# A fused two-layer transformer kernel: attention values weighed in four column tiles, the down product computed transposed and turned back

## The chip, the cores and the metric

The kernel runs on one core of one Trainium2 chip. The metric is the device time of one execution in microseconds (us), lower is better. The engines are named as in the profile: PE is TensorE (its weight loads are listed as PEld), DVE is VectorE, ACT is ScalarE, POOL is GpSimd, SP is SyncE, which only issues transfers here. All data is fp32, apart from a small mask product in bf16.

## The reference

32 sequences of 164 tokens (36 image patches, embedded by a product with a 768x192 matrix, and 128 text tokens), 192 features each, go through two layers:

```python
h = concat([patches @ W.T + b + pos, txt], axis=1)                 # 32 x 164 x 192
h = h + attn0(norm(h)) @ Wo.T          # 6 heads of 32, an added row-constant score, softmax
h = h + gelu(norm(h) @ in_w.T + in_b) @ out_w                       # 192 -> 768 -> 192
h = h + (attn1(norm(h)) @ w_proj + b_proj)      # 12 heads of 16, causal softmax
h = h + moe(norm(h))                   # 8 experts, top 2, capacity; 192 -> 768 -> 192
```

`norm` subtracts the mean of a row and divides by its standard deviation. In both attentions the values are weighed by the softmax (`attn @ v`) and then projected. The change touches the weighing of both attentions, the input of both projections, the second product of the feed-forward network (768 to 192, called the down product here), and the order of some VectorE and ScalarE work.

## The kernel before

**Tiling.** The 164 tokens of a sequence are two tiles of 82 rows (`HT`). The residual stream `h` stays in on-chip memory, 64 tiles of 82x192. An fp32 matmul stands twice in the trace (two passes over its columns), a transpose once.

**Stages.** The first block of the program handles one sequence per round `i` of a loop (`batch_loop`; rounds 4 to 29 are a hardware loop, the rest is unrolled), and four sequences are under way at once. In round `i` the engines do, for sequence `i`, attention 0 and its projection (`runs(i, 0)`); for `i - 1` the feed-forward network (`runs(i, 1)`); for `i - 2` queries, keys, scores and softmax of attention 1 (`runs(i, 2)`); for `i - 3` the rest of attention 1, the projection and the router logits (`runs(i, 3)`); and the first norm and the queries, keys and values of `i + 1` (`runs(i, -1)`). A second block then scatters tokens to the experts, runs them, and gathers; the change doesn't touch it.

**What sets the order.** Each engine runs a list of instructions in the order in which the code of its `body` is written. Nothing is reordered by a scheduler; engines meet at semaphores. The eight PSUM banks are shared by a table, `USES` (a row is name, lag in rounds, bank, in PE's order). `free(name)` makes PE wait until the previous user of a bank has been copied out (its semaphore `..._taken`); `need` makes DVE or ACT wait until PE has filled a bank (`..._in_psum`); `have` makes PE wait until a copy was made. Bank 3 is used in a round by the transposed probabilities of attention 1 and 0 and last by `v1`; bank 4 likewise, last by `x3T`. So PE's first transposes of a round (`probs1(0)` and `probs1(1)`, line 844) wait for DVE's `v1` copy (line 1240) and `x3T` copy (line 1247) of the round before.

**The steps around the change**, with the profile's lines:

- `weigh0` (856) and `weigh1` (870, 875): the transposed product of values and softmax, `out[32 features, 164 tokens]`, with 32-column weights placed in three column groups of the array at a time. Six heads (or six pairs of heads) give two blocks of 96 rows: `att0` and `att1` are 96 x 2 x 164. Line 856 has 4 groups of three matmuls of 164 columns; line 870 has 4 such groups, line 875 has 4 groups of three of 82 columns.
- `project` (883): four matmuls from `att`, 96 rows deep, 192 columns each, into `proj0` or `proj1`.
- the down product (966): for each of two tiles 6 matmuls of 192 columns, weights `hid` (128x82), into `ffn`. DVE adds it to `h` (`add_rows`, 1062).
- After each sublayer DVE makes the statistics of the next norm (`norm_stats` 1040, `norm_var` 1046 and 1049), POOL raises the variance to -0.5 (`inv_std`, 644), DVE applies it (`norm_apply`, 1055), and PE transposes it (`turn`, 721).
- Attention scores: PE fills three banks (`scores0` 794, `scores1_early` 806 and 809, `scores1_late` 818 and 822); DVE takes row maxima (`top0` 1070, `top1` 1083), ACT the exponentials with their sums (`exps0` 1291, `exps1` 1301), DVE inverts the sums (1088, 1093), DVE and POOL multiply (1098; 652, 657), PE transposes (`probs0` 831, `probs1` 844), ACT and DVE copy the result out of PSUM (1275, 1109).
- ACT's order in a round: copy `probs1T_0`, `exps0(0)`, copies `probs1T_2`, `probs1T_4`, `exps0(1)`, five copies (`x2T`, `x1T`, `att1`, `probs0T_0`, `probs0T_1`), `exps1(0)`, six GELUs (1334), `exps1(1)`, copy `x4T`, `exps1(2)`, `q0` (1345), `v0`. It loads a function table before and after the GELUs.
- PE's order near the change: product up (729, 736), `proj1` (883), `scores1_late(0)`, `weigh0`, down product, `proj0` (883), `turn x4T`, `scores1_late(1)`.

## Time and profile before

Three runs took 1644.08, 1648.54 and 1649.66 us (median 1648.54). The profiled execution took 1645.41 us, and its trace spans 1643.6 us.

| engine | busy us | share of span |
|---|---|---|
| PE | 1547.8 | 94% |
| PEld | 1351.9 | 82% |
| ACT | 870.9 | 53% |
| DVE | 868.6 | 53% |
| POOL | 775.3 | 47% |

How to read it: the shares are means over the whole program. The first block fills the first 1060 us or so, of which the stretch from 106 to 985 us is the steady loop; what is worth something there is read from the order in time within one round. The rows below are therefore mostly rows of one round, from 527.29 us to 557.65 us, given engine by engine: start in us, duration in us, engine, line, operation, output<-input, shapes, number of instructions merged into the row, and in brackets the idle time ahead of it with what ended it.

### The profile page before, as it was taken

To read this page: it belongs to the slowest core of one execution; us is meant where nothing else is said; L and a number is where in the kernel's file an instruction comes from. 1 tells how busy PE (TensorE), PEld (TensorE's weight loads), DVE (VectorE), ACT (ScalarE), POOL (GpSimd) and SP (SyncE) were. 2 spreads that over 40 slices of the span, in tenths; PEclk is the share of its full clock that TensorE was granted. 3 is DMA by queue.
4 is the path that set the end of the run, shared out by engine and by line. 5 is a ranking of instruction groups with operands and counts; after the bars stand their busy time and mean duration, and the time that the engine had idled before them with its cause. 6 is when DMAs were issued, how large, how long until landed. Compare 5 with 4: busy or idle time off the path is not lost. (4 is left out here: it accounts for less than half of the span.)

```text
span 1643.6 us, 39931 instructions
## 1 busy us (share of the span) xinstructions
PE 1547.8 (94%) x14640; PEld 1351.9 (82%) x14640; DVE 868.6 (53%) x2546; ACT 870.9 (53%) x3307; POOL 775.3 (47%) x692
## 2 busy tenths in 40 slices
PE   7799999999999999999999997779788999999996
PEld 6678888888888888888888886668778999999996
DVE  2377787777777777777777867543120212210101
ACT  1367677677677677677676773412222232233332
POOL 0134434444343433434444442505676877876456
PEclk9689999999999999999999997769898999999998
DMA  9995000000000000000000000264232333333322
GB/s 254 174 206 173 1 0 0 0 0 0 0 0 0 0 0 0 0 0 0 0 0 0 0 2 1 56 183 129 66 72 69 94 73 79 88 78 82 88 49 42
DMA packets 102296, 84.67 MB, mean 52 GB/s; under 512 B 33775, under 2 KB 96197, under 8 KB 102244
## 3 DMA queue, kind: packets, MB, share of 16 engines
q1 hardware_dynamic: 62668, 58.34, 14.5%
q0 software_dynamic: 33024, 16.67, 5.5%
q10 hardware_dynamic: 6552, 8.95, 1.7%
q8 instruction: 34, 0.56, 0.1%
q14 instruction: 18, 0.15, 0.0%
HBM read 39.92 MB, written 42.95 MB: 50 GB/s over the span
## 5 line engine op out<-in xcount | busy, mean ns | idle before, releaser
L1301 ACT ACTIVATE arena<-bank,arena 82x82 f32<-82x82 f32 (+1 forms) x768 | 263.7, 359 | 117.2 <-DVE arena L1083 117.2
L657 POOL TENSOR_TENSOR arena<-arena 82x492 f32<-82x492 f32 x180 | 178.4, 1004 | 241.2 <-DVE arena L1093 241.2
L1509 PE MATMUL bank<-arena 128*104 128x192 f32 x1536 | 265.2, 330 | 0.0
L1509 PEld LDWEIGHTS bank<-arena 128*104 128x104 f32 x1536 | 245.4, 170 | 15.8 <-issue 15.8
L1275 ACT ACTIVATE arena<-bank 82x492 f32<-82x492 f32 (+1 forms) x318 | 151.0, 525 | 178.3 <-PE bank L844 107.2
L1489 PE MATMUL bank<-arena 128*128 128x208 f32 (+1 forms) x1536 | 235.7, 354 | 0.0
L1489 PEld LDWEIGHTS bank<-arena 128*128 128x128 f32 (+1 forms) x1536 | 204.0, 193 | 17.0 <-issue 16.6
L644 POOL TENSOR_TENSOR arena<-arena,con 82x2 f32<-82x2 f32 x128 | 89.1, 696 | 258.2 <-DVE arena L1049 258.2
L544 POOL DMA_INDIRECT slots_in<-arena,to_slot_g x128 | 181.0, 1414 | 50.9 <-issue 49.9
L1426 POOL DMA_INDIRECT arena<-slots_out,from_slot_g x112 | 164.5, 1469 | 40.7 <-issue 37.9
L1553 DVE SCALAR_TENSOR_TENSOR arena<-arena,h 82x192 f32<-82x192 f32 x56 | 19.8, 412 | 281.0 <-DMA arena<-slots_out,from_slot_g 281.0
L652 POOL TENSOR_TENSOR arena<-arena 82x492 f32<-82x492 f32 x64 | 92.6, 1463 | 155.7 <-DVE arena L1088 155.7
L1590 ACT ACTIVATE arena<-bank 128x416 f32<-128x416 f32 (+1 forms) x256 | 89.5, 437 | 130.3 <-PE bank L1489 130.3
L1301 ACT ACTIVATION_READ_ACCUMULATOR arena<-bank,arena 82x1 f32 x768 | 155.6, 203 | 0.0
L729 PE MATMUL bank<-arena 128*96 128x164 f32 (+1 forms) x896 | 154.7, 314 | 0.0
L1291 ACT ACTIVATE arena<-bank,arena 82x164 f32<-82x164 f32 x384 | 144.7, 392 | 8.3 <-DVE arena L1070 8.3
L1083 DVE TENSOR_REDUCE arena<-bank 82x2 f32<-82x328 f32 (+1 forms) x288 | 125.0, 487 | 44.4 <-PE bank L809 41.2
L966 PE MATMUL bank<-arena 128*82 128x192 f32 x768 | 132.7, 330 | 3.3 <-ACT arena L1334 3.0
L729 PEld LDWEIGHTS bank<-arena 128*96 128x96 f32 (+1 forms) x896 | 131.7, 182 | 1.1 <-issue 0.5
L966 PEld LDWEIGHTS bank<-arena 128*82 128x82 f32 x768 | 115.2, 153 | 20.4 <-issue 9.2
L1608 ACT ACTIVATE arena<-bank 104x384 f32<-104x384 f32 x56 | 27.4, 490 | 171.7 <-PE bank L1509 171.7
L844 PE MATMUL bank<-con,arena 82*82 82x82 f32 x1152 | 106.9, 244 | 7.5 <-DVE arena L1109 7.2
(127 smaller groups left out, 2574.0 us busy)
## 6 DMA issues: line engine op xcount, KB each, us to landing
slots_in<-arena SPq DMA_DIRECT2D x1, 10088.0 KB, 65.7
arena<-slots_in SPq DMA_DIRECT2D x64, 157.6 KB
slots_out<-arena SPq DMA_DIRECT2D x1, 9984.0 KB, 92.1
slots_out<-arena ACTq DMA_DIRECT2D x56, 156.0 KB
arena<-in_wi SPq DMA_DIRECT2D x16, 384.0 KB, 5.9
arena<-in_wo_moe SPq DMA_DIRECT2D x8, 576.0 KB, 8.0
out<-arena SPq DMA_DIRECT2D x14, 240.0 KB
arena<-in_patchesT SPq DMA_DIRECT2D x2, 1296.0 KB, 11.2
```

The costliest lines, as they stand in the source:

```text
L544: nc.gpsimd.indirect_dma_start(out=slots_in, out_offset=bass.IndirectOffsetOnAxis(ap=to_slot_g[:, n:n + 1], axis=0), in_=xg[:, n % GT, :], ...
L657: op = P.tensor_tensor(rows, rows, inv, ALU.mult)
L729: mm(b[0:wide, m * T:(m + 1) * T], w[:, 1 - half, col + m * wide:col + (m + 1) * wide], xT[:, 1 - half, :], start=(m == 0), stop=False)
L844: op = tr(b[0:HT, j * HT:(j + 1) * HT], src, ident[0:HT, 0:HT])
L966: op = mm(b[0:HT, t * D:(t + 1) * D], hid[:, m, t * HT:(t + 1) * HT], ffn_out_s[:, m, :], start=(m == 0), stop=(m == FM - 1))
L1083: V.tensor_reduce(o, s, AX.X, ALU.max, negate=True).then_inc(nmax1_made[g], 1)
L1275: A(dst, src, ACT.Copy).then_inc(taken[name], 1)
L1291: op = A(p0[:, t, hd, :], bank[r][0:HT, m * T:(m + 1) * T], ACT.Exp, bias=nmax0[:, t, hd:hd + 1], accum_out=sum0[:, t, hd:hd + 1])
L1301: op = A(dst[:, hd, :], bank[r][0:HT, n * w:(n + 1) * w], ACT.Exp, bias=nmax1[:, t, hd:hd + 1], accum_out=sum1[:, t, hd:hd + 1])
L1426: P.indirect_dma_start(out=yg[:, n, :], out_offset=None, in_=slots_out, in_offset=bass.IndirectOffsetOnAxis(ap=from_slot_g[:, n:n + 1], ax ...
L1489: return mm(hid_banks[b][:, k * SLOTS:(k + 1) * SLOTS], wi_s[e][rows, c, m * 128:(m + 1) * 128], xinT[e % 2][rows, c, :], start=start, sto ...
L1509: op = mm(y_banks[e % 2][0:CT, t * D:(t + 1) * D], hidT[e % 2][:, m, t * CT:(t + 1) * CT], wo_moe_s[e][:, m, :], start=(m == 0), stop=(m = ...
```

## The change

- **Weighing in four column tiles.** `weigh0` puts heads 0 to 3 in four column groups at once (8 matmuls, line 863 of the changed kernel), and heads 4 and 5 with their two halves of the keys in one group of four (4 matmuls, line 867), so that two partial sums of each of these heads stand in different rows. `weigh1` does the same with head pairs (lines 880, 887, 891, 894). `att0` and `att1` become 128 x 2 x 164. The rows of `wo` and `w_proj` that belong to the last two heads (128 to 191) are loaded twice (`load_halves`), into rows 0 to 63 and 64 to 127, so that the projection, now 128 rows deep, adds the partial sums. That is three transfers for each of the two matrices where there was one.
- **The down product turned.** It is computed as `ffnT` (features x tokens): 6 matmuls with 128-column weights and, for the last 64 features, 6 with 64-column weights in two column groups, 164 columns each. ACT copies `ffnT` out (128x328) after `exps1(1)`. After `proj0` PE turns it back with two transposes and two matmuls against a stacked 64-column identity, which also adds the two partial sums. `ffn` moves from bank 6 to bank 4, and `ffnT` takes bank 6.
- **Order.** DVE makes `top1(2)` and `norm_apply(2)` ahead of the statistics of norm 1, and `norm_apply(1)` moves behind the `k0` copy. `invert0(0)` moves ahead of `top0(1)`. The copy of `probs1T_5` moves from DVE to ACT, ahead of `exps0(1)`. `weigh1` waits for `probs1T_3` and `probs1T_5` only after its first 8 matmuls, and the down product for `hid_b` after three.

```diff
-        + [("scores1_1", 2, 0), ("att0", 0, 5), ("ffn", 1, 6), ("proj0", 0, 7), ("x4T", 3, 5)]
+        + [("scores1_1", 2, 0), ("att0", 0, 5), ("ffnT", 1, 6), ("proj0", 0, 7), ("ffn", 1, 4), ("x4T", 3, 5)]
...
+            def load_halves(dst, src):
+
+                load(dst[:, 0, :], src[0:128, :], weights_in)
+                for p0 in (0, 64):
+                    load(dst[p0:p0 + 64, 1, :], src[128:D, :], weights_in)
...
                 def weigh0():
 
                     b = free("att0")
-                    for m in range(2):
-                        have(pe, f"probs0T_{m}", at)
-                        have(pe, f"probs0T_{2 + m}", at)
-                        for kt in range(2):
-                            for r in range(3):
-                                hd = 3 * m + r
-                                op = mm(b[32 * r:32 * r + 32, m * T:(m + 1) * T], v0[:, kt, 32 * hd:32 * hd + 32],
-                                        p0T[:, kt, hd, :], start=(kt == 0), stop=(kt == 1))
+                    for u in range(4):
+                        have(pe, f"probs0T_{u}", at)
+                    for kt in range(2):
+                        for r in range(4):
+                            mm(b[32 * r:32 * r + 32, 0:T], v0[:, kt, 32 * r:32 * r + 32],
+                               p0T[:, kt, r, :], start=(kt == 0), stop=(kt == 1))
+                    for r in range(4):
+                        hd, kt = 4 + r % 2, r // 2
+                        op = mm(b[32 * r:32 * r + 32, T:2 * T], v0[:, kt, 32 * hd:32 * hd + 32],
+                                p0T[:, kt, hd, :], start=True, stop=True)
...
-                    for m in range(2):
-                        for u in ((0, 2, 3), (1, 4, 5))[m]:
-                            have(pe, f"probs1T_{u}", at)
...
+                    for u in (0, 1, 2, 4):
+                        have(pe, f"probs1T_{u}", at)
+                    for odd in range(2):
+                        for r in range(4):
+                            hd = 2 * r + odd
+                            mm(b[32 * r:32 * r + 32, 0:T], v1[:, 0, hd, :], p1aT[:, hd, :],
+                               start=(odd == 0), stop=False)
+                    for u in (3, 5):
+                        have(pe, f"probs1T_{u}", at)
...
                 if runs(i, 1):
-                    b = free("ffn")
+                    b = free("ffnT")
                     have(pe, "hid_a", at)
-                    have(pe, "hid_b", at)
-                    for t in range(2):
-                        for m in range(FM):
-                            op = mm(b[0:HT, t * D:(t + 1) * D], hid[:, m, t * HT:(t + 1) * HT],
-                                    ffn_out_s[:, m, :], start=(m == 0), stop=(m == FM - 1))
-                    op.then_inc(full["ffn"], 1)
+                    for m in range(FM):
+                        if m == 3:
+                            have(pe, "hid_b", at)
+                        mm(b[:, 0:T], ffn_out_s[:, m, 0:128], hid[:, m, :], start=(m == 0), stop=False)
+                    for m in range(3):
+                        for half in range(2):
+                            op = mm(b[64 * half:64 * half + 64, T:2 * T], ffn_out_s[:, m + 3 * half, 128:D],
+                                    hid[:, m + 3 * half, :], start=False, stop=(m == 2))
+                    op.then_inc(full["ffnT"], 1)
                 if runs(i, 0):
                     have(pe, "att0", at)
                     project("proj0", att0, wo_s)
+                if runs(i, 1):
+                    have(pe, "ffnT", at)
+                    b = free("ffn")
+                    for t in range(2):
+                        tr(b[0:HT, t * D:t * D + 128], ffT[:, t * HT:(t + 1) * HT], ident)
+                        op = mm(b[0:HT, t * D + 128:(t + 1) * D], ffT[:, T + t * HT:T + (t + 1) * HT], stacked,
+                                start=True, stop=True)
+                    op.then_inc(full["ffn"], 1)
...
                 if runs(i, 0):
+                    invert0(0, at)
                     top0(1, at)
-                if runs(i, 3):
-                    take_probs("probs1T_5", p1T_unit(5), probs_bank("probs1T_5"), at)
-                if runs(i, 0):
-                    invert0(0, at)
+                if runs(i, 0):
                     over_sum0(0, at)
...
                 if runs(i, 0):
                     add_rows("proj0", i, at)
-                    norm_stats(1, i, stats_made[1])
-                    norm_var(1, stats_made[1], at(1), at(1))
                 if runs(i, 2):
                     top1(2, at)
                 if runs(i, 1):
                     norm_apply(2, i - 1, at(0))
                 if runs(i, 0):
-                    norm_apply(1, i, at(1))
+                    norm_stats(1, i, stats_made[1])
+                    norm_var(1, stats_made[1], at(1), at(1))
                 if runs(i, -1):
                     need(dve, "k0", at)
                     take_k0(bank_of("k0"))
+                if runs(i, 0):
+                    norm_apply(1, i, at(1))
...
+                    take("probs1T_5", p1T_unit(5), probs_bank("probs1T_5"), at)
                 if runs(i, 0):
                     exps0(1, at)
...
+                if runs(i, 1):
+                    take("ffnT", ffT, bank_of("ffnT")[:, 0:2 * T], at)
                 if runs(i, 3):
                     take("x4T", x4T.rearrange("p c t -> p (c t)"), bank_of("x4T")[:, 0:2 * T], at)
```

TensorE, in the loop, from the down product to the transpose of `x4T`. Before (line 966 is the down product, 883 is `proj0`, 721 is `turn`):

```order
L966 MATMUL bank<-arena 82x192 [waits hid_b_taken,hid_a_taken]
L966 MATMUL bank<-arena 82x192 x11
L883 MATMUL bank<-arena 82x192 [waits hid_b_taken,att0_taken]
L883 MATMUL bank<-arena 82x192 x3
L721 MATMUL bank<-con,arena 128x82 [waits att0_taken,x4_made]
L721 MATMUL bank<-con,arena 128x82 x3
```

TensorE at the same place in the changed kernel (985 and 988 are the down product, 902 is `proj0`, 998 and 999 turn it back, 730 is `turn`):

```order
L985 MATMUL bank<-arena 128x164 [waits hid_a_taken]
L985 MATMUL bank<-arena 128x164 x2
L985 MATMUL bank<-arena 128x164 [waits hid_b_taken]
L985 MATMUL bank<-arena 128x164 x2
L988 MATMUL bank<-arena 64x164 x6
L902 MATMUL bank<-arena 82x192 [waits hid_b_taken,att0_taken]
L902 MATMUL bank<-arena 82x192 x3
L998 MATMUL bank<-con,arena 82x128 [waits probs0T_3_taken,ffnT_taken]
L999 MATMUL bank<-con,arena 82x64
L998 MATMUL bank<-con,arena 82x128
L999 MATMUL bank<-con,arena 82x64
L730 MATMUL bank<-con,arena 128x82 [waits att0_taken,x4_made]
```

Where 12 matmuls stood ahead of `proj0`, 12 others stand, and four more instructions behind `proj0` wait for ACT's copy of `ffnT`.

VectorE, in the loop, from the statistics of norm 1 to the copy of `k0`. Before (1040 to 1049 are the statistics, 1083 is `top1(2)`, 1055 is `norm_apply`, 1132 is `k0`; `rstd3` and `rstd2` are norms 2 and 1 of the code):

```order
L1040 BN_STATS arena<-h 82x6 [waits proj0_taken,consts_in]
L1040 ISA
L1040 BN_STATS arena<-h 82x6
L1046 BN_AGGR arena<-arena 82x2 [waits stats2_made,consts_in]
L1046 BN_AGGR arena<-arena 82x2
L1049 TENSOR_SCALAR arena<-arena 82x2 [waits mv2_made]
L1083 TENSOR_REDUCE arena<-bank 82x2 [waits scores1_2_in_psum] x3
L1055 TENSOR_SCALAR arena<-h,arena 82x192 [waits rstd3_made]
L1055 TENSOR_SCALAR arena<-h,arena 82x192
L1055 TENSOR_SCALAR arena<-h,arena 82x192 [waits rstd2_made]
L1055 TENSOR_SCALAR arena<-h,arena 82x192
L1132 TENSOR_TENSOR arena<-bank,arena 96x328 [waits k0_in_psum]
```

VectorE at the same place in the changed kernel (1113 is `top1(2)`, 1085 is `norm_apply`, 1070 to 1079 are the statistics, 1162 is `k0`, 1269 is `v1`):

```order
L1113 TENSOR_REDUCE arena<-bank 82x2 [waits scores1_2_in_psum,proj0_taken,consts_in]
L1113 TENSOR_REDUCE arena<-bank 82x2 [waits scores1_2_in_psum] x2
L1085 TENSOR_SCALAR arena<-h,arena 82x192 [waits rstd3_made]
L1085 TENSOR_SCALAR arena<-h,arena 82x192
L1070 BN_STATS arena<-h 82x6
...
L1070 BN_STATS arena<-h 82x6
L1076 BN_AGGR arena<-arena 82x2 [waits stats2_made,consts_in]
...
L1079 TENSOR_SCALAR arena<-arena 82x2 [waits mv2_made]
L1162 TENSOR_TENSOR arena<-bank,arena 96x328 [waits k0_in_psum]
L1085 TENSOR_SCALAR arena<-h,arena 82x192 [waits rstd2_made]
L1085 TENSOR_SCALAR arena<-h,arena 82x192
L1269 TENSOR_TENSOR arena<-bank,arena 82x12x2x16 [waits v1_in_psum]
```

The statistics of norm 1 stand between the two applications now, and the wait for `rstd2` stands behind `k0` and ahead of `v1`.

ScalarE, in the loop, ahead of `exps0(1)` in the changed kernel (1304 is a copy, 1320 is `exps0`; before, the row of `probs1T_5` is missing here and stands on VectorE):

```order
L1304 ACTIVATE arena<-bank 82x6x82 [waits probs1T_2_in_psum]
L1304 ACTIVATE arena<-bank 82x6x82 [waits probs1T_4_in_psum]
L1304 ACTIVATE arena<-bank 82x492 [waits probs1T_5_in_psum]
L1320 ACTIVATE arena<-bank,arena 82x164 [waits nmax0_1_made]
L1320 ACTIVATE arena<-bank,arena 82x164
```

ACT now waits for one more bank of PE ahead of its second set of exponentials.

## Rows read from the trace of the kernel before

**Rows 1.** The table of waits, TensorE, 200 to 1000 us: total, times, longest

```profile
PE bank L721 <- DVE arena L1055: 1.4, 1, 1.4
```

**Rows 2.** Windows: start:end, length, busy of PE, PEld, DVE, ACT, POOL, PE clock, DMA

```profile
400.00:600.00 200.00, 199.11 (x2277) 169.36 (x2275) 150.41 (x435) 146.05 (x596) 81.28 (x87) 1.00 0.00 0
970.00:1000.00 30.00, 28.50 (x314) 23.73 (x312) 21.46 (x60) 21.19 (x89) 12.29 (x14) 0.97 0.00 1
```

**Rows 3.** Timeline of TensorE: proj1, weigh0, down product, proj0; first and last weigh0

```profile
105.94 1.31 PE L856 MATMUL bank<-arena 82*32 82x164 f32 x24
...
527.29 1.53 PE L883 MATMUL bank<-arena 96*82 96x192 f32 x8
...
529.81 1.31 PE L856 MATMUL bank<-arena 82*32 82x164 f32 x24
531.13 4.10 PE L966 MATMUL bank<-arena 128*82 128x192 f32 x24
535.07 1.47 PE L883 MATMUL bank<-arena 96*82 96x192 f32 x8
...
557.65 1.53 PE L883 MATMUL bank<-arena 96*82 96x192 f32 x8
...
985.02 1.31 PE L856 MATMUL bank<-arena 82*32 82x164 f32 x24
```

**Rows 4.** Timeline of TensorE, the round's start: probs1, weigh1, product up

```profile
543.67 1.05 PE L844 MATMUL bank<-con,arena 82*82 82x82 f32 x12
...
549.80 0.77 PE L870 MATMUL bank<-arena 82*32 82x164 f32 x12
550.39 0.46 PE L875 MATMUL bank<-arena 82*32 82x82 f32 x12
...
554.81 1.88 PE L729 MATMUL bank<-arena 128*128 128x164 f32 x12
```

**Rows 5.** Timeline of VectorE, one round

```profile
529.06 0.55 DVE L1062 TENSOR_TENSOR h<-bank,h 82x384 f32 x1 [0.97 <-PE bank L883]
529.72 0.62 DVE L1040 BATCH_NORM_STATS2 arena<-h 82x6 f32 x2
...
531.69 0.67 DVE L1055 TENSOR_SCALAR arena<-h,arena 82x192 f32 x2 [0.81 <-POOL arena L644]
532.28 1.30 DVE L1083 TENSOR_REDUCE arena<-bank 82x2 f32<-82x328 f32 x3
...
535.39 0.55 DVE L1062 TENSOR_TENSOR h<-bank,h 82x384 f32 x1
...
537.17 0.55 DVE L1062 TENSOR_TENSOR h<-bank,h 82x384 f32 x1
...
540.13 1.60 DVE L1055 TENSOR_SCALAR arena<-h,arena 82x192 f32 x4
...
542.06 0.54 DVE L1240 TENSOR_TENSOR arena<-bank,arena 82x384 f32<-82x384 f32 x1
...
543.75 1.31 DVE L1070 TENSOR_REDUCE arena<-bank 82x2 f32<-82x328 f32 x3 [0.44 <-PE bank L794]
...
546.62 1.02 DVE L1166 SCALAR_TENSOR_TENSOR arena<-bank,con,arena 96x328 f32<-96x328 f32 x2 [0.24 <-PE bank L736]
...
547.97 0.66 DVE L1109 COPY arena<-bank 82x492 f32<-82x492 f32 x1
```

**Rows 6.** Timeline of ScalarE, one round

```profile
532.80 0.39 ACT L1301 ACTIVATE arena<-bank,arena 82x164 f32<-82x164 f32 x1 [0.51 <-DVE arena L1083]
...
536.86 0.44 ACT L1275 ACTIVATE arena<-bank 128x328 f32<-128x328 f32 x1 [1.70 <-PE bank L721]
...
544.33 0.58 ACT L1275 ACTIVATE arena<-bank 82x492 f32<-82x492 f32 x1 [1.83 <-PE bank L844]
...
549.35 0.38 ACT L1291 ACTIVATE arena<-bank,arena 82x164 f32<-82x164 f32 x1
...
551.58 2.04 ACT L1275 ACTIVATE arena<-bank 128x328 f32<-128x328 f32 x5
```

46 lines of the change are left out of this document (26 added, 20 removed).

## The prediction

> **What bounds the kernel now.** I read the table of waits for TensorE first. Between 200 and 1000 us it waits for another engine once, for 1.4 us [rows 1], and it is busy 199.11 of 200 us at full clock [rows 2]. So in the loop PE's own list of work is the bound. A round is 557.65 - 527.29 = 30.36 us, from `proj1` to `proj1`, and between the first and last undisturbed `weigh0` there are (985.02 - 105.94) / 30.36 = 29 rounds [rows 3]. VectorE and ScalarE are busy 75% and 73% of the time [rows 2], but their timelines show that they mostly follow PE closely. The reader should see there which work of theirs lies between two waits of PE: that is the second limit, and it decides once PE gets shorter.
>
> **PE's work, part by part.** All by rows of one round.
>
> The down product takes 535.07 - 531.13 = 3.94 us up to `proj0` [rows 3]. The new one has the form of the product up in length: 6 matmuls of 164 columns with full weights, then 12 records that run in pairs. The product up takes 557.65 - 554.81 = 2.84 us [rows 3, 4]. That saves 1.10 us. The new one pairs column halves where the product up pairs row halves; if that pairing failed, the 6 unpaired matmuls would cost as much again as the first 6, 1.88 us, and nothing would be saved. I take 2.84.
>
> Turning back is two transposes of 128 columns and two matmuls of 64 (four records). 12 transposes of 82 take 1.05 us [rows 4], 0.09 each, so six records take about 0.56 us. Bounds 0.4 and 0.8.
>
> `weigh0`: 1.31 us for four groups [rows 3]; a group's 2 x 164 columns take 0.27 at 2.4 GHz (by the clock of rows 2), so three groups take 1.04 and 0.27 goes. `weigh1`: groups of 164 columns go from 4 to 3 and groups of 82 from 4 to 2 + 1; 0.27 + 0.14 = 0.41 goes. The lower bound is nothing saved at all, if four weight loads per group cost what the columns save: the load rate with four groups is not in this trace. The 82-column row, 12 records in 0.46 us [rows 4], is the nearest.
>
> The Trainium skill ("TensorE: Matmul & The Clock Gate", section "Wait — 56ns, not 53.3ns?") puts a floor of about 25 ns between the starts of two matmuls, however short. By it, as an estimate, the 24 records of 82 columns in the new `weigh1` would take 0.6 us in place of 0.41, and the saving there would be 0.2 us smaller. Twelve records in 0.46 us neither break nor prove this.
>
> The projection keeps four matmuls of 192 columns; it is 128 rows deep in place of 96, and depth does not show in the rows. PE's list thus gets shorter by 1.10 + 0.27 + 0.41 - 0.56 = 1.22 us, to 29.14 us. If that were all, 29 rounds would give 35 us.
>
> The four extra transfers of weights belong to the start and come ahead of work that other loads hold up too. I take 0, with 1 us as the upper bound. Filling and draining rounds get a shorter product and a longer chain through the extra copy; I take 0, with +-3 us.
>
> **The chain that takes over.** I follow what PE waits for in the changed order, from the start of `proj1`, and take each step's length from the rows.
>
> 1. `proj1` to the first exponential of `exps1(1)`: DVE adds, makes norm 4's statistics, waits for POOL, applies, and takes maxima. 532.80 - 527.29 = 5.51 us [rows 3, 6]. Nothing in it changes.
> 2. Six exponentials: 551.58 - 549.35 = 2.23 [rows 6].
> 3. ACT copies `ffnT`, a 128x328 copy: 0.44 [rows 6], with the hop 0.5. Until now PE was already at `x4T` and ACT had nothing to do here but wait 1.70 us.
> 4. PE turns back, DVE sees it. Six transposes until ACT reads them: 544.33 - 543.67 = 0.66 [rows 4, 6]; an add into `h` starts 0.24 later than the modelled end of the matmul (527.29 + 1.53 against 529.06) [rows 3, 5]. 0.9. PE has meanwhile finished `proj0`, which waits for the `att0` copy behind the maxima (532.28 + 1.30 + 0.4, about 534.0, plus 1.3 for the product [rows 3, 5]), so it comes to the turn at 535.3 and waits until 535.5. The 1.1 us saved on the down product end in these two waits.
> 5. DVE: `ffn` added, statistics of norm 3, to the next add: 537.17 - 535.39 = 1.78 [rows 5].
> 6. `proj0` added: 529.72 - 529.06 = 0.66 [rows 5].
> 7. `top1(2)`: 1.22 (1.30 less 0.08 of overlap) [rows 5].
> 8. `norm_apply(2)`: 532.28 - 531.69 = 0.59 [rows 5].
> 9. Statistics of norm 2, POOL's power, until the next application can start: 531.69 - 529.72 = 1.97 [rows 5]. `k0` hides in it. Before, the maxima and another application hid POOL's part; now 0.4 us of it is bare.
> 10. `norm_apply(1)`: 0.7, between 0.59 and the 0.8 that two of the four at 540.13 took [rows 5].
> 11. `v1`, `x3T`, a reciprocal, the logits and the loop's turn, up to `top0(0)`: 543.75 - 542.06 = 1.69, of which 0.44 was idle [rows 5]; with something for the turn 1.4.
> 12. `top0(0)` to the copy of `probs1T_3`: 547.97 - 543.75 = 4.22, less 0.24 idle, plus 0.66 for the copy and 0.05 for the hop: 4.69 [rows 5].
> 13. PE makes `probs1T_5` (it waited for that copy, bank 4), ACT copies it: 0.66 + 0.5 = 1.15 [rows 4, 6]. This copy was DVE's, behind the maxima; on ACT it stands ahead of `exps0(1)`.
> 14. `exps0(1)` and five copies: 2.23 + 2.04 = 4.27 [rows 6].
> 15. PE's last six transposes, `probs0(3)`: half of 1.05, 0.5 [rows 4].
> 16. The product up, to `proj1`: 2.84.
>
> The sum is 30.91 us. The same walk gives the start of `v1` at about 543.5 us, 1.4 later than in the trace (542.06) [rows 5]. PE needs it copied, 0.54 later, for bank 3, and began `probs1(0)` at 543.67: so its slack was about 1.1 us, and it now waits about 0.4. DVE works from there without a pause, so the lateness is carried to step 13. The cycle closes with everything moved alike, so it repeats.
>
> The period of the loop is the longer of the two, 30.91 against PE's 29.14. That is 0.55 us above the 30.36 before, and 29 rounds give +16 us. From the profiled execution's 1645.4 us I come to 1661 us. The median of the runs shown, 1648.5, is 3 us above that execution; I don't add this, and let the range hold it. Bounds of the steps: down to 30.5 if the hops, the turn and step 10 are all at their lower ends, up to 31.3 if at their upper ends: 1649 to 1673.
>
> **The rivals.**
>
> *PE's saving comes through (faster).* The mechanism is that the chain above is shorter than PE's list somewhere, because two of its links don't touch: the place is DVE's stretch from the `ffn` add to the `probs1T_3` copy, some 13 us, into which `norm_apply(1)`'s wait for POOL was moved. The price: every 0.1 us less per round is 2.9 us. It decides at 0.55 us: from there on the kernel is faster, and the full 1.77 would give 1645.4 - 35 = 1610. For it: DVE idles 25% of the time, PE's list really is 1.2 us shorter, and DVE has one copy less. Against it: DVE's idle time lies ahead of step 5, where it must wait for ACT and PE, not in the stretch. A likely value for this case is half of the full gain, 1628.
>
> *The two cancel.* The period stays within 0.17 us of 30.36, because the lateness of `v1` stays inside PE's slack of 1.1 us. 1645 to 1649.
>
> *The clock falls.* The waits of PE add up to 30.9 - 29.1 = 1.8 us a round, 6% of it. Between 970 and 1000 us PE was busy 95% and the granted clock was 0.97 of 2.4 GHz, where it had been 1.00 [rows 2]. About a third of the cycle is PE's own work (steps 4, 13, 15, 16 and the `proj1` of step 1). If short drops to 1.2 GHz hit it as in that window, 3% of 10 us, 0.3 us a round, adds 9 us: 1670; drops that come more often would give 1680.
>
> *The change doesn't do what it says:* column groups don't overlap in fours or pairs. PE's list would then be 30.4 or longer, close to the chain; 1665.
>
> The Trainium skill ("TensorEngine Tiling (Array Packing)", section "PSUM Bottleneck") warns that tiling speeds up the products, not the emptying of PSUM, and that the copies can become the bound. This is the direction of my forecast, and the trace agrees so far: ACT has 0.44 us more to copy ahead of PE's next step. By that rule alone the loop would stay near 30.4 to 30.9.
>
> **How the numbers follow.** Chain as read, 0.52; the clock or the missing overlap on top of it, 0.13; cancel, 0.13; PE's saving comes through in part or whole, 0.22. About 0.3% (5 us) is what a measurement of this kernel can tell from no change. Faster 0.22, same 0.14, slower 0.64. The likeliest case's own range is 1649 to 1673. To hold 8 in 10 I go down to 1630, into the faster case, and up to 1678.
>
> **What would show it.** Right: weigh0 to weigh0 about 30.9 us in the middle of the loop; PE waits ahead of the turning-back transposes for ACT, ahead of `probs1(0)` for DVE's `v1` (about 0.4 us) and ahead of `probs1(5)` for DVE's copy; PE's busy time is lower by about 20 to 35 us while the span grows; the two down product rows together near 2.8 us. DVE waits about 1 us ahead of the `ffn` add and 0.4 us ahead of `norm_apply(1)`. Wrong: a period under 30.2 us; no wait at `probs1(0)`, which would mean that steps 5 to 10 are shorter than read; or a down product above 3.5 us, which would mean that the pairs don't overlap.

## The result and the profile after

The changed kernel took 1683.38 us (median of 4 runs, 1680.75 to 1687.96) against 1646.31 for the kernel before in runs beside it: a ratio of 1.0227, 95% interval 1.0201 to 1.0252. It is slower by 37 us. The forecast was slower, by 16 us, with 1678 as the end of the range: the sign came, the size did not. The profiled execution took 1684.51 us and spans 1682.7, which is 39.1 us more than the span before. From the third to the last `weigh0` it is 1022.09 - 106.09 = 916.0 us against 879.1 [rows 3], so 36.9 of the 39.1 lie in the loop:

```profile
106.09 0.76 PE L863 MATMUL bank<-arena 82*32 82x164 f32 x16
...
1022.09 0.76 PE L863 MATMUL bank<-arena 82*32 82x164 f32 x16
```

The third `weigh0` starts 0.15 us later than before (105.94), so the extra transfers of weights cost next to nothing. The other 2 us come behind the loop.

The page and the windows of the changed kernel first (busy us and share; then start:end, length, busy of PE, PEld, DVE, ACT, POOL, PE clock, DMA):

```profile
PE 1538.9 (91%) x14832; PEld 1318.7 (78%) x14832; DVE 862.0 (51%) x2514; ACT 897.1 (53%) x3371; POOL 762.6 (45%) x692
```

```profile
400.00:600.00 200.00, 188.67 (x2226) 154.70 (x2223) 146.77 (x415) 143.77 (x581) 76.98 (x84) 0.98 0.00 0
520.00:530.00 10.00, 9.11 (x89) 7.35 (x88) 7.16 (x22) 4.79 (x22) 3.37 (x4) 1.00 0.00 0
530.00:540.00 10.00, 9.79 (x129) 8.54 (x130) 7.53 (x19) 6.37 (x27) 3.81 (x4) 0.83 0.00 0
```

PE is busy 188.67 of 200 us where it was 199.11 [rows 2]. It also did less: 9 us less in the whole span (1538.9 against 1547.8), where 20 to 35 less were forecast; at the lower clock the same work counts as more busy time. And its clock is 0.98 in the loop, where it was 1.00. The second and third windows show how: a stretch of 10 us at 0.83 between stretches at 1.00.

TensorE in the middle of the loop of the changed kernel (start, duration, line, shapes, number, idle time ahead with its releaser). The first two rows are a round that holds the slow stretch, and the rest is a round without one:

```profile
515.58 0.76 PE L863 MATMUL bank<-arena 82*32 82x164 f32 x16
...
548.16 0.77 PE L863 MATMUL bank<-arena 82*32 82x164 f32 x16
...
576.98 1.53 PE L902 MATMUL bank<-arena 128*82 128x192 f32 x8
...
579.51 0.76 PE L863 MATMUL bank<-arena 82*32 82x164 f32 x16
...
580.48 1.95 PE L985 MATMUL bank<-arena 128*128 128x164 f32 x12
582.36 1.06 PE L988 MATMUL bank<-arena 128*64 128x164 f32 x12
583.73 1.53 PE L902 MATMUL bank<-arena 128*82 128x192 f32 x8 [0.31 <-DVE arena L1242]
585.24 0.31 PE L998 MATMUL bank<-con,arena 128*82 128x128 f32 x1
...
585.75 0.46 PE L730 MATMUL bank<-con,arena 82*128 82x82 f32 x4
...
591.88 0.72 PE L1040 MATMUL bank<-arena 128*82 128x8 f32 x8 [0.36 <-ACT arena L1377]
...
594.13 1.05 PE L853 MATMUL bank<-con,arena 82*82 82x82 f32 x12 [0.77 <-DVE arena L1269]
...
599.56 0.62 PE L853 MATMUL bank<-con,arena 82*82 82x82 f32 x6 [0.25 <-DVE arena L1139]
...
600.68 0.78 PE L880 MATMUL bank<-arena 82*32 82x164 f32 x16
601.27 0.47 PE L887 MATMUL bank<-arena 82*32 82x82 f32 x16
601.56 0.46 PE L891 MATMUL bank<-arena 82*32 82x164 f32 x8
...
602.10 1.05 PE L840 MATMUL bank<-con,arena 82*82 82x82 f32 x12
...
608.34 1.53 PE L902 MATMUL bank<-arena 128*82 128x192 f32 x8
```

What to see: PE's own work shrank nearly as computed. `weigh0` is 580.48 - 579.51 = 0.97 us (1.32 from 529.81 to 531.13 in [rows 3]), `weigh1` 602.10 - 600.68 = 1.42. The down product is finished after 582.36 + 1.06 - 580.48 = 2.94 us where it took 3.94, and turning back takes 585.75 - 585.24 = 0.51. But PE now waits in four places that had no wait before: for `att0` (0.31), `q0` (0.36), `v1` (0.77) and `probs1T_3` (0.25), 1.7 us together. No wait shows ahead of the turning back: ACT's copy of `ffnT` ends at 584.75 + 0.44 = 585.19 us, and PE comes from `proj0` at the same moment (585.24). So two paths end there together, one through that copy and one through `att0` and `proj0`. The round is 608.34 - 576.98 = 31.36 us, and 548.16 - 515.58 = 32.58 where the clock falls. Before, it was 30.36 [rows 3].

VectorE in the same round of the changed kernel, from the `ffn` add to the copy of `probs1T_3`:

```profile
586.08 0.55 DVE L1092 TENSOR_TENSOR h<-bank,h 82x384 f32 x1 [1.00 <-PE bank L999]
...
587.86 0.55 DVE L1092 TENSOR_TENSOR h<-bank,h 82x384 f32 x1
588.50 1.31 DVE L1113 TENSOR_REDUCE arena<-bank 82x2 f32<-82x328 f32 x3
589.73 0.66 DVE L1085 TENSOR_SCALAR arena<-h,arena 82x192 f32 x2
590.31 0.61 DVE L1070 BATCH_NORM_STATS2 arena<-h 82x6 f32 x2
...
592.27 1.34 DVE L1085 TENSOR_SCALAR arena<-h,arena 82x192 f32 x2 [0.40 <-POOL arena L653]
593.54 0.54 DVE L1269 TENSOR_TENSOR arena<-bank,arena 82x384 f32<-82x384 f32 x1
...
594.55 1.29 DVE L1100 TENSOR_REDUCE arena<-bank 82x2 f32<-82x328 f32 x3
...
596.35 1.24 DVE L1085 TENSOR_SCALAR arena<-h,arena 82x192 f32 x2
...
598.85 0.65 DVE L1139 COPY arena<-bank 82x492 f32<-82x492 f32 x1
```

GpSimd beside it (653 is the power for norm 2, 666 are `over_sum1(3)` and then `(4)` and `(5)`, 678 adds a bias to `h`):

```profile
591.54 0.69 POOL L653 TENSOR_TENSOR arena<-arena,con 82x2 f32<-82x2 f32 x1 [2.87 <-DVE arena L1079]
592.20 1.01 POOL L666 TENSOR_TENSOR arena<-arena 82x492 f32<-82x492 f32 x1
594.66 1.97 POOL L666 TENSOR_TENSOR arena<-arena 82x492 f32<-82x492 f32 x2 [1.45 <-DVE arena L1123]
596.59 0.88 POOL L678 TENSOR_TENSOR h<-h,arena 82x384 f32 x1
```

The same two instructions (line 1085) take 0.66 us at 589.73, while GpSimd is idle, and 1.34 and 1.24 us at 592.27 and 596.35, while GpSimd works. The two at 592.27 end 0.40 us after GpSimd's product does (592.20 + 1.01 = 593.21, 592.27 + 1.34 = 593.61), which is about one of them. The first of the two is the one that is held: alone it takes 1.06 us, where the median of these instructions is 0.37.

ScalarE of the changed kernel: the first exponential of `exps1(1)`, the copy of `ffnT`, the start of `exps0(1)`, the five copies:

```profile
582.49 0.39 ACT L1330 ACTIVATE arena<-bank,arena 82x164 f32<-82x164 f32 x1 [0.72 <-DVE arena L1113]
...
584.75 0.44 ACT L1304 ACTIVATE arena<-bank 128x328 f32<-128x328 f32 x1
...
600.70 0.39 ACT L1320 ACTIVATE arena<-bank,arena 82x164 f32<-82x164 f32 x1
...
602.94 2.04 ACT L1304 ACTIVATE arena<-bank 128x328 f32<-128x328 f32 x5
```

### The profile page after: what moved, and what is told of

It reads as the page before. It is cut to its first block and busy times, and to the rows that moved or that the text cites. A ratio compares the mean times of both kernels' runs of the same rounds, so it can differ in the third digit from the quotient of the medians.

```text
span 1682.7 us, 40388 instructions
## 1 busy us (share of the span) xinstructions
PE 1538.9 (91%) x14832; PEld 1318.7 (78%) x14832; DVE 862.0 (51%) x2514; ACT 897.1 (53%) x3371; POOL 762.6 (45%) x692
## 5 line engine op out<-in xcount | busy, mean ns | idle before, releaser
L1304 ACT ACTIVATE arena<-bank 82x492 f32<-82x492 f32 (+1 forms) x382 | 182.5, 523 | 203.5 <-PE bank L853 153.9
L666 POOL TENSOR_TENSOR arena<-arena 82x492 f32<-82x492 f32 x180 | 178.5, 1005 | 211.3 <-DVE arena L1123 211.3
L738 PE MATMUL bank<-arena 128*96 128x164 f32 (+1 forms) x896 | 162.3, 325 | 1.6 <-DVE h L1092 1.0
L1330 ACT ACTIVATION_READ_ACCUMULATOR arena<-bank,arena 82x1 f32 x768 | 162.5, 212 | 0.0
L661 POOL TENSOR_TENSOR arena<-arena 82x492 f32<-82x492 f32 x64 | 79.7, 1246 | 175.1 <-DVE arena L1118 175.1
L853 PE MATMUL bank<-con,arena 82*82 82x82 f32 x1152 | 111.3, 246 | 36.5 <-DVE arena L1269 24.2
L1085 DVE TENSOR_SCALAR arena<-h,arena 82x192 f32 (+1 forms) x256 | 121.4, 514 | 40.2 <-POOL arena L653 40.2
L738 PEld LDWEIGHTS bank<-arena 128*96 128x96 f32 (+1 forms) x896 | 138.3, 189 | 3.1 <-DVE h L1092 1.3
L853 PEld LDWEIGHTS bank<-con,arena 82*82 82x82 f32 x1152 | 89.0, 125 | 63.7 <-DVE arena L1269 32.6
```

The costliest lines, as they stand in the source:

```text
L666: op = P.tensor_tensor(rows, rows, inv, ALU.mult)
L738: mm(b[0:wide, m * T:(m + 1) * T], w[:, 1 - half, col + m * wide:col + (m + 1) * wide], xT[:, 1 - half, :], start=(m == 0), stop=False)
L853: op = tr(b[0:HT, j * HT:(j + 1) * HT], src, ident[0:HT, 0:HT])
L1085: op = V.tensor_scalar(XN[n][:, t, :], tile1(b, t).rearrange("p a d -> p (a d)"), mv[n][:, t, 0:1], rstd[n][:, t:t + 1], ALU.subtract, ALU ...
L1304: A(dst, src, ACT.Copy).then_inc(taken[name], 1)
L1330: op = A(dst[:, hd, :], bank[r][0:HT, n * w:(n + 1) * w], ACT.Exp, bias=nmax1[:, t, hd:hd + 1], accum_out=sum1[:, t, hd:hd + 1])
```

## The chain, step by step, against the trace

The steps are those of the prediction. The measured times run from the start of one row above to the start of the next; 604.98 is the end of the five copies (602.94 + 2.04).

| step | forecast | measured |
|---|---|---|
| 1 `proj1` to `exps1(1)` | 5.51 | 582.49 - 576.98 = 5.51 |
| 2, 3 exponentials, `ffnT` copy, hop | 2.73 | 585.24 - 582.49 = 2.75 |
| 4 turning back | 0.9 | 586.08 - 585.24 = 0.84 |
| 5 `ffn` added, norm 3 | 1.78 | 587.86 - 586.08 = 1.78 |
| 6, 7, 8 `proj0`, maxima, norm 3 applied | 2.47 | 590.31 - 587.86 = 2.45 |
| 9 statistics of norm 2 and POOL | 1.97 | 592.27 - 590.31 = 1.96 |
| **10 `norm_apply(1)`** | **0.7** | **593.54 - 592.27 = 1.27** |
| 11 `v1` to `top0(0)` | 1.4 | 594.55 - 593.54 = 1.01 |
| **12 `top0(0)` to `probs1T_3` copied, PE starts** | **4.69** | **599.56 - 594.55 = 5.01** |
| 13 `probs1T_5` through PE and ACT | 1.15 | 600.70 - 599.56 = 1.14 |
| 14 `exps0(1)` and five copies | 4.27 | 604.98 - 600.70 = 4.28 |
| 15, 16 last transposes, product up | 3.34 | 608.34 - 604.98 = 3.36 |
| sum | 30.91 | 31.36 |

Nine lines of twelve are right to 0.1 us. Step 10 was put 0.57 too short and step 12 0.32 too short, both at an application of a norm beside GpSimd; step 11 was put 0.39 too long. The errors of steps 11 and 12 nearly cancel, which is luck, and the small ones take off another 0.05. That leaves 0.45 us a round, and step 10 is the term that makes it.

## The experiments

All ratios are against the kernel before, measured beside each group of runs, with 95% intervals. That kernel took 1646.3 us beside the changed kernel, 1640.5 beside e1 to e4, 1647.6 beside e5 to e8 and 1643.3 beside e9 to e12, so runs of different groups are compared by their ratios and rounds, not by their medians. "Round" is the usual length of a round in the loop of the one profiled execution; longer ones are counted among its 29.

| run | median us | ratio | round us |
|---|---|---|---|
| changed kernel | 1683.4 | 1.0227 (1.0201 to 1.0252) | 31.36, 8 of 29 at 32.5 to 32.6 |
| e1 weighing only | 1646.4 | 1.0028 (1.0005 to 1.0051) | 30.42 |
| e2 turned product only | 1688.9 | 1.0301 (1.0276 to 1.0326) | 31.38, 9 of 29 at 32.9 to 33.0 |
| e3 old order behind `proj0` | 1686.9 | 1.0278 (1.0239 to 1.0317) | 31.20, 6 of 29 at 32.8 and 3 at 34.3 |
| e4 GpSimd's product earlier | 1653.0 | 1.0080 (1.0058 to 1.0101) | 30.67, one at 31.88 |
| e5 e4, `proj0` added first | 1646.5 | 1.0009 (0.9990 to 1.0029) | 30.43 |
| e6 small transposes in a wait | 1687.1 | 1.0251 (1.0221 to 1.0281) | 31.36, 8 of 29 at 32.6 |
| e7 e1, two waits mended | 1636.4 | 0.9929 (0.9909 to 0.9949) | 30.06, two at 31.7 |
| e8 e7, GpSimd's product earlier | 1634.3 | 0.9918 (0.9891 to 0.9945) | 30.05, one at 31.7 |
| e9 large matmuls in a wait | 1676.1 | 1.0181 (1.0153 to 1.0210) | 31.36 |
| e10 e8, maxima first | 1615.4 | 0.9833 (0.9808 to 0.9858) | 29.44 |
| e11 e9, one gap more | 1676.5 | 1.0193 (1.0166 to 1.0221) | 31.36 |
| e12 two waits mended only | 1637.1 | 0.9958 (0.9944 to 0.9973) | 30.20 |

### e1: the weighing alone

The hunks of the change on `load_halves`, `weigh0`, `weigh1` and the size of `att0` and `att1`, put into the kernel before, and nothing else.

> The kernel before with the four-wide weighing of both attentions alone (and the 128-row projections); down product and order of VectorE and ScalarE as before. In the trace of after, weigh0 is 0.35 us and weigh1 0.42 us shorter than before. Theory A (PE's list was the bound, and the loss of the change comes from the chain through the turned product): nothing in the chain of VectorE changes, the v1 copy had 1.0 us of slack, so the round falls by about 0.77 us to 29.6, 29 rounds give -22 us: about 1624, ratio 0.987, clock at 1.00 in the loop. Rival B (any shortening of PE only exposes waits and makes the clock fall): ratio 1.00 or above, waits of PE of 0.5 us and more per round.

Theory A missed: the round stayed at 30.42. Rival B had the ratio and the waits (0.29 + 0.20 us a round), but not the clock, which stayed at 1.00. TensorE of e1 (860 is `weigh0`, 982 the down product, 837 `probs0`):

```profile
529.22 0.76 PE L860 MATMUL bank<-arena 82*32 82x164 f32 x16
...
530.56 4.10 PE L982 MATMUL bank<-arena 128*82 128x192 f32 x24 [0.29 <-ACT arena L1350]
...
551.72 0.59 PE L837 MATMUL bank<-con,arena 82*82 82x82 f32 x6 [0.20 <-POOL arena L658]
```

Both savings end in a wait at once: behind `weigh0` PE waits for the GELUs, behind `weigh1` for GpSimd's product for `probs0(1)`. The rest of the 0.77 us that the weighing got shorter is not seen as a wait; pauses this short vanish inside merged rows. So the kernel before was not held by PE's list alone, as the prediction had said from [rows 1, 2]. It stood at two limits of nearly the same length, and one of them showed no wait.

### e2: the turned product alone

The hunks on `ffnT`, `ffn` and the stacked identity, in the kernel before.

> The kernel before with the turned down product alone: weighing, order of VectorE and the copy of probs1T_5 as before. Theory A (the turned product with its copy is what makes the chain long): the ffn add starts about 9.1 us behind proj1 in place of 8.1, q0 is copied about 15.8 us behind it, and the round is about 31.3 us; ratio 1.02, with the clock falling now and then as in after. Rival C (the new order on VectorE, or the copy moved to ScalarE, is what costs): the round stays near 30.4 or under it, ratio 0.98 to 1.00.

As theory A had it: 31.38 us a round and ratio 1.03. TensorE and VectorE of e2 (886 is `proj1`, 1076 the `ffn` add, 724 a `turn`, 1069 an application of a norm):

```profile
610.26 1.53 PE L886 MATMUL bank<-arena 96*82 96x192 f32 x8
...
625.16 0.50 PE L724 MATMUL bank<-con,arena 82*128 82x82 f32 x4 [0.81 <-DVE arena L1069]
```

```profile
619.35 0.55 DVE L1076 TENSOR_TENSOR h<-bank,h 82x384 f32 x1 [1.00 <-PE bank L983]
```

The `ffn` add starts 619.35 - 610.26 = 9.09 us behind `proj1`, where it was 535.39 - 527.29 = 8.10 [rows 3, 5]. These 0.99 us are the 1.0 us by which the round got longer. The turned product with its copy costs the whole loss by itself in the old order, and it does so without a new collision with GpSimd: the four applications take 1.60 us there as before. PE meets the longer chain at another place than in the changed kernel: ahead of a `turn` (0.81) and for `q0` (0.56), not for `v1`.

### e3: the old order behind the `proj0` add

```diff
                 if runs(i, 0):
                     add_rows("proj0", i, at)
+                    norm_stats(1, i, stats_made[1])
+                    norm_var(1, stats_made[1], at(1), at(1))
                 if runs(i, 2):
                     top1(2, at)
                 if runs(i, 1):
                     norm_apply(2, i - 1, at(0))
                 if runs(i, 0):
-                    norm_stats(1, i, stats_made[1])
-                    norm_var(1, stats_made[1], at(1), at(1))
+                    norm_apply(1, i, at(1))
```

> The changed kernel with VectorE's order behind the proj0 add as before: norm 2's statistics, then top1(2), norm_apply(2), norm_apply(1), k0, v1. Theory A: v1 is copied about 0.8 us earlier, but top1(2) and with it q0 about 1 us later, so that PE comes to probs1(0) at about the same place; the round is within 0.2 us of the changed kernel's 31.36, time within 0.5% of it, 1675 to 1690. Rival C (the move of the maxima and third norm is the loss): the round falls to 30.5 or less, about 1655.

31.20 in place of 31.36, within the stated time. The move of the maxima and the third norm is neither the loss nor a cure: with it PE waits 0.36 us for `q0` and 0.77 for `v1`; without it 0.81 ahead of the `turn` of e2, 0.56 for `q0` and none for `v1`. The shorter usual round brought nothing in time, because the slow rounds are longer here (the loop took 920.7 us against 916.0).

### e4: GpSimd's product out of the way

```diff
+                if runs(i, 2) and not (isinstance(i, int) and i >= B):
+                    over_sum1(3, at)
                 if runs(i, 0):
                     inv_std(1, at(1))
                 if runs(i, 2) and not (isinstance(i, int) and i >= B):
-                    over_sum1(3, at)
                     over_sum1(4, at)
```

> The changed kernel with one move on GpSimd: over_sum1(3) ahead of inv_std(1), into GpSimd's idle time. Theory D (norm_apply(1) takes 1.34 us in place of 0.67 because GpSimd's 82x492 product runs beside it): norm_apply(1) falls to about 0.67, PE's wait of 0.77 us at probs1(0) falls to about 0.2, the round to about 30.85, time about 1668, and lower (1657) if the short drops of the clock go too. Rival (the second instruction is slow for another reason, such as the tile that it reads): norm_apply(1) still takes 1.3 us, same time as after.

One row of VectorE decides it, `norm_apply(1)` of e4 (the next, `norm_apply(0)` at 521.58, still has GpSimd beside it and takes 1.24):

```profile
518.18 0.67 DVE L1086 TENSOR_SCALAR arena<-h,arena 82x192 f32 x2 [0.41 <-POOL arena L653]
```

The windows of e4:

```profile
400.00:600.00 200.00, 193.33 (x2352) 158.56 (x2350) 144.34 (x422) 152.32 (x612) 78.04 (x85) 1.00 0.00 0
```

1.34 us became 0.67, the round 30.67, and the clock is back at 1.00 here; one slow round is left in the loop (0.87 between 850 and 860 us). The loop of the profiled execution got shorter by 28.4 us: 0.69 x 29 = 20.0 by the usual round, and the rest by seven slow rounds fewer. By the ratios the gain is 1.5%, 24 us. Theory D holds, with about the lower of its two times (1657).

### e5: `proj0` added while the turned product is waited for

```diff
+                if runs(i, 0):
+                    add_rows("proj0", i, at)
                 if runs(i, 1):
                     add_rows("ffn", i - 1, at)
                     norm_stats(2, i - 1, stats_made[2])
                     norm_var(2, stats_made[2], at(0), at(0))
-                if runs(i, 0):
-                    add_rows("proj0", i, at)
```

> The kernel of e4 (changed kernel, over_sum1(3) earlier on GpSimd) with VectorE adding proj0 ahead of ffn, in the 1.0 us in which it waits for the turned product. Theory A (the chain through the ffn add, norm 3, top1(2), norm 2 and v1 sets the round): the 0.65 us of the proj0 add leave the chain, 0.54 of it are gained because proj0 itself comes late; the round falls from 30.67 to about 30.1, 29 rounds give -16 us against e4: about 1638, near the kernel before. Rival (something else sets 30.67, ScalarE's copies ahead of exps1(0) or the waits of PE for q0): no change against e4, 1653.

The round fell by 0.24 us, not 0.54, and the ratio from 1.008 to 1.001, 12 us. PE now waits for `v1` again, 0.46 us a round, where in e4 it waited 0.36 for `q0` and no wait for `v1` showed (table of waits of e5, TensorE, 400 to 800 us: total, times, longest):

```profile
PE bank L854 <- DVE arena L1270: 6.0, 13, 0.5
```

The reason is the one of e4 again. VectorE reaches `norm_apply(2)` earlier now, and GpSimd's `over_sum1(3)` runs beside it; VectorE and GpSimd of e5:

```profile
535.80 1.02 DVE L1086 TENSOR_SCALAR arena<-h,arena 82x192 f32 x2
```

```profile
535.41 1.01 POOL L666 TENSOR_TENSOR arena<-arena 82x492 f32<-82x492 f32 x1
```

The two instructions take 1.02 us where they took 0.66 alone: 0.36 us are lost there, which is about what is missing. With both moves the changed kernel is level with the kernel before and no better.

### e6, e9, e11: what lets the clock fall

Into PE's wait for `v1`, ahead of `probs1(0)`, go instructions whose result nobody reads. e6 puts in eight 82x82 transposes, e9 two large matmuls, e11 those and a third one ahead of `proj0`:

```diff
+                if runs(i, 3) and runs(i, 0):
+                    for _ in range(2):
+                        mm(bank[7][:, 0:180], ffn_in_s[:, 0, 0:128], ffn_in_s[:, 1, 0:180], start=True, stop=True)
                 if runs(i, 3):
                     probs1(0)
```

> The changed kernel with 8 extra transposes of the identity (82x82, their result is read by nobody) in the place where PE waits 0.77 us for v1, ahead of probs1(0). Theory E (the 1.2 us that every third round takes longer come from PE's clock falling after PE has waited): PE is busy in the gap, the granted clock stays at 1.00 in the loop, all rounds take 31.36, and the time falls by about 10 us to 1673 although PE does more. Rival F (the longer rounds come from something else that recurs every three rounds, transfers or the start of the loop body): the same pattern of 31.36 and 32.57, 1684 or more.

> The changed kernel with two extra fp32 matmuls (128 rows, 128 columns of weights, 180 columns moving, 0.6 us, result read by nobody) in PE's wait for v1 ahead of probs1(0). e6 filled this gap with 8 transposes and every third round still had its slow stretch. Theory E2 (what PE does there counts, not only that it is busy: full matmuls hold the clock, small transposes do not): the granted clock stays at 1.00, all rounds take 31.36 us, time about 1673. Rival F2 (filling this gap doesn't hold the clock, whatever fills it): the pattern of 31.36 and 32.57 stays, 1684.

> The kernel of e9 with one more such matmul (0.3 us) in PE's wait for att0 ahead of proj0. If one gap filled is not enough and it is the sum of the waits of a round that lets the clock fall, rounds of 32.57 become rarer than in e9; if e9 already has none, it stays at 31.36. If only the stretch ahead of the fall counts (the one around probs1(0)), e11 and e9 are alike.

TensorE of e6 in a slow round (923 are the eight transposes, 738 the product for `q1` and `k1`):

```profile
529.60 0.77 PE L923 MATMUL bank<-con 82*82 82x82 f32 x8
...
531.38 2.42 PE L738 MATMUL bank<-arena 128*96 128x164 f32 x8
```

Its gap is full, and yet a product close behind it takes 2.42 us in place of 1.29, about twice as long, so it ran at 1.2 GHz. Eight rounds of 29 are slow, as without the filling. With the large matmuls no round is longer than 31.38. The windows of e9:

```profile
400.00:600.00 200.00, 193.39 (x2275) 158.42 (x2274) 149.00 (x421) 145.61 (x588) 77.54 (x85) 1.00 0.00 0
```

PE was as busy in e6 (193.45 of 200 us) as in e9 (193.39), and the clock was 0.98 and 1.00 in these windows; over the whole kernel it was 0.946 to 0.949 in the four runs of e6 and 0.953 to 0.958 in those of e9. So here it was the kind of work in the gap and not the busy time that held the clock; theory E was right that the slow rounds are the clock, and wrong that any filling holds it. The ratio is 1.025 in e6 and 1.018 in e9. Against the changed kernel (1.023) it fell by about 8 us, with intervals that overlap a little; the loop of the profiled execution went from 916.0 to 906.7 us, 9.3 less. That is what the slow stretches cost. The second filled gap (e11) adds nothing.

The waits alone don't decide it either: e5 waits 1.0 us a round and has no slow round, while e7 and e8 wait 0.4 us a round and have two and one (clock 0.83 in e8 between 780 and 790 us).

### e7, e8, e10, e12: the two limits of the kernel before

e7 is e1 with `invert0(0)` ahead of `top0(1)`, and this down product:

```diff
                     have(pe, "hid_a", at)
-                    have(pe, "hid_b", at)
-                    for t in range(2):
-                        for m in range(FM):
+                    for m in range(FM):
+                        if m == 3:
+                            have(pe, "hid_b", at)
+                        for t in range(2):
```

> The kernel of e1 (before, with four-wide weighing) with the two waits mended that took its gain: invert0(0) ahead of top0(1) on VectorE, so that GpSimd's product for probs0(1) starts earlier, and the down product with its loop over the six blocks outside, waiting for the second half of the GELUs only after three of them. Theory G (the kernel before stood at two limits at once: PE's list of 30.37 us, and a second cycle of just the same length through probs1T_4, exps0(1), exps1(0) and the GELUs back to the down product): both waits go, the round falls to 29.6 to 29.8, about 1624, ratio 0.986 to 0.990. Rival (a third wait takes their place at once): 30.2 to 30.4, ratio 1.00.

30.06, between the two: 0.36 us of the 0.77 came. Now PE waits at a third place, for `q0` ahead of the logits (1362 is the copy of `q0`). In the table of waits of e7, TensorE, 400 to 800 us, it is the only row:

```profile
PE bank L1027 <- ACT arena L1362: 5.1, 13, 0.4
```

e8 is e7 with the move of e4 on GpSimd.

> The kernel of e7 with over_sum1(3) ahead of inv_std(1) on GpSimd. In this order of VectorE the product would otherwise run beside norm_apply(2) and norm_apply(1) (1.60 us for the four instructions, in rows of before). Theory: the four take about 1.3 us, v1 is copied 0.3 us earlier; this gives a gain over e7 (up to 0.3 us a round, 9 us) only if PE waits for v1 or q0 there in e7; if PE doesn't, the time is that of e7 within 0.3%.

Same time as e7 within the interval: there PE doesn't wait for `v1`, and a faster VectorE brings nothing.

e10 takes up the wait for `q0`:

```diff
                 if runs(i, 0):
                     add_rows("proj0", i, at)
-                    norm_stats(1, i, stats_made[1])
-                    norm_var(1, stats_made[1], at(1), at(1))
                 if runs(i, 2):
                     top1(2, at)
+                if runs(i, 0):
+                    norm_stats(1, i, stats_made[1])
+                    norm_var(1, stats_made[1], at(1), at(1))
                 if runs(i, 1):
                     norm_apply(2, i - 1, at(0))
-                if runs(i, 0):
-                    norm_apply(1, i, at(1))
                 if runs(i, -1):
                     need(dve, "k0", at)
                     take_k0(bank_of("k0"))
+                if runs(i, 0):
+                    norm_apply(1, i, at(1))
```

> The kernel of e8 (weighing in four, two waits mended, over_sum1(3) earlier) with VectorE's top1(2) ahead of norm 2's statistics and the k0 copy between norm_apply(2) and norm_apply(1). In e7 and e8 PE waits 0.4 us a round for q0, which ScalarE copies behind exps1(2), which waits for top1(2). Theory: top1(2) comes 1.07 us earlier, the wait for q0 goes, v1 isn't later than before (541.7 against 542.06 in the terms of the trace of before), and the round falls from 30.06 to PE's list, 29.6 to 29.7; 29 rounds give -12 us against e8: about 1622, ratio 0.984. Rival (the chain through v1 or another wait ends there too): 30.0, ratio 0.992.

The windows of e10:

```profile
400.00:600.00 200.00, 199.62 (x2382) 169.99 (x2381) 155.91 (x450) 151.59 (x625) 81.88 (x88) 1.00 0.00 0
```

29.44 us a round, no wait of PE left in the table, and 1615.4 us, 1.7% faster than the kernel before (0.9833, 0.9808 to 0.9858). This is the best version of the study: the weighing of the change without the turned product, with the two waits mended, GpSimd's product earlier and the maxima first.

e12 is the kernel before with the two waits of e7 mended and nothing else.

> The kernel before with only the two waits mended (invert0(0) ahead of top0(1), second half of the GELUs waited for after half of the down product) and the weighing as before. Theory G (the kernel before stands at two equal limits): a shorter second cycle alone moves nothing, PE's list stays at 30.37; ratio 1.00. Rival (the waits alone brought the gain of e7): ratio 0.993.

A small miss: 0.9958. The round fell to 30.20, so PE's list of before is 30.20 or less and the second cycle is the one that held it at 30.37. e10 agrees: 30.20 less the 0.77 us that the weighing saves is 29.43, and 29.44 was measured. So the whole saving arrives once nothing waits. The trace of before hides the difference inside merged rows, and not as a wait. The first `probs0` row of the kernel before, and the same of e12:

```profile
551.64 1.19 PE L831 MATMUL bank<-con,arena 82*82 82x82 f32 x12
```

```profile
516.50 1.05 PE L831 MATMUL bank<-con,arena 82*82 82x82 f32 x12
```

The 0.14 us fit the wait for GpSimd that e1 shows at this place.

## Why the prediction was wrong in size

- **What bounds the kernel.** Wrong in part. The prediction took PE's own list of work as the bound. That holds only to 0.17 us a round (e12), and the list is not the only limit: a second cycle through GELUs, the down product, `probs1T_4`, `exps0(1)`, `probs0(1)` and `exps1(0)` had nearly the same length. e1 shows what this does: 0.77 us of PE's work less, nothing gained. [Rows 1] shows one wait of PE in 800 us, and the prediction read that as "nothing else is close". The parts of this cycle were not mended one by one, so which of them was the last to give is open.
- **PE's work.** Right in sum. Down product 2.94 (2.84 forecast), turning back 0.51 (0.56), `weigh0` 0.35 saved (0.27), `weigh1` 0.42 saved (0.41). A quarter of the `weigh0` row, 1.31 / 4 = 0.33, would have been nearer than the 0.27, which 164 columns at 2.4 GHz give only if they are counted four times and not two. The 16 records of line 887 start within 601.56 - 601.27 = 0.29 us, 18 ns each: the floor of about 25 ns that the Trainium skill names ("TensorE: Matmul & The Clock Gate", section "Wait — 56ns, not 53.3ns?") did not hold for 32-column tiles in four groups, and the measurement decides.
- **The chain.** The step that failed is step 10 of the sum, with step 12 behind it: 1.27 us for 0.7 and 5.01 for 4.69. The prediction gave `norm_apply(1)` an upper end of 0.8, from four instructions of which GpSimd's product covered only a part, while the change moves `norm_apply(1)` to the moment at which GpSimd's next product starts: that product waits behind the same power in GpSimd's order. The chain came out 0.45 us longer a round, 13 us in 29 rounds, and e4 shows the cause of step 10 by taking it away; step 12 was not taken apart. The rest of the chain held in its steps, apart from step 11, and three of the four waits named came (`att0`, `v1` at 0.77 for 0.4, and `probs1T_3`). The wait ahead of the turning back did not show, because `proj0` came just as late, and the wait for `q0` (0.36) was not foreseen.
- **GpSimd beside VectorE.** The Trainium skill ("SBUF — State Buffer", section "SBUF: two separate sides") says that VectorE and GpSimd share a pair of ports, which whichever starts first holds for its whole instruction while the other is blocked, if VectorE's instruction is of a kind that needs them. The trace agrees: 0.66 us alone, 1.34 beside a product of 1.01 that started 0.07 earlier, with one more instruction behind its end. With the product's 1.01 and 0.33 for that instruction, rows of the kernel before would have given 1.3 for step 10.
- **The clock.** A rival with 0.13 and 9 us. It came on top of the chain, as the rival had it: 8 slow rounds, 9.5 us by the rounds and about 8 by e9. Its price was right, in part by luck, as it was spread over all rounds (0.3 us in each) and came as 1.2 us in eight. Its chance was too low, and the sum that gave the time had nothing for it. That the waits of the longer chain bring it is likely, as the kernel before has no slow round, but e6 and e8 show that it doesn't follow from them alone.
- **The sum.** 16 us forecast for the chain, 13 for what it was mis-sized by, 10 for the clock, less about 3 at the loop's two ends (the first full rounds took 30.4 and 30.6, the last 30.2), make 36 of the 36.9 us; 2 us lie outside of the loop. The 31.36 us of a round lie just above the upper bound of 31.3 that the prediction gave its steps.
- **"PE's saving comes through".** It did not, in the changed kernel. e10 shows that it can: with the weighing alone and the waits mended in turn (two, then one), 0.93 us a round come through, 0.76 of them more than the two waits give alone (e12). Nothing here shows that the turned product's own saving can be had.

## What to carry to other kernels

An engine that never waits in the trace may stand beside a second cycle of the same length. Before counting on a shorter list, follow the cycle that closes through the other engines, and expect each gain to end in the next wait until all are mended (30.42 in e1, 30.06 in e7, 29.44 in e10). When an instruction of VectorE that reads and writes on-chip memory moves, look at what GpSimd does at its new place: it can double. A copy through another engine in the middle of a product costs its hop, its copy, and its place in that engine's order: here the chain got 1.0 us longer (e2), and the 1.0 us of products that it saved stood where PE had to wait anyway.

## What the runs showed of the hardware

- Two 82x192 subtract-and-multiply instructions of VectorE take 0.66 us alone and 1.2 to 1.3 us beside GpSimd's products of 82x492 (changed kernel, e4); 1.02 where the product was already under way for 0.4 us (e5).
- With fp32 weights of 32 columns in four column groups, a group of four matmuls takes as long as a group of three: 24 records of 164 columns in 0.97 us for three groups, against 1.32 for four.
- The granted clock fell for a short stretch in 8 of 29 rounds when PE waited 1.7 us a round, and did so too with the longest wait filled by small transposes (e6); it did not fall with the same wait filled by 128x128 weights and 180 columns (e9). With the waits 0.7 us shorter it fell in one round (e4), and with waits of only 0.4 us a round still in two (e7) and one (e8). Each count is of one profiled execution. What in PE's work decides between such cases is open.
